# Row transposes behind one up chunk, power summed behind three gathered sums in place of four

## The edit

On VectorE the fourth gathered sum (s = 3) is no longer done ahead of `pw` (the power, sum of the two squares); it is done after the lo part of `pT`, right ahead of the fifth. On TensorE the transposes of the next tile's `x2n` come after one chunk of the up product in place of two; three chunks follow them. Nothing is added or left out.

```diff
                 if has(r, u, 1):
                     upto(dve, "acc0_done", r, u, 1)
-                    for s in range(0, 4):
+                    for s in range(0, 3):
                         gather_sum(r, u, s)
                 if has(r, u, 2):
                     ...
                     V.tensor_tensor(pT[:, 1].rearrange("p c h -> p (c h)"), tr[:, 0],
                                     pT[:, 0].rearrange("p c h -> p (c h)"), ALU.subtract).then_inc(S["pT_lo"], 1)
                 if has(r, u, 1):
+                    gather_sum(r, u, 3)
                     gather_sum(r, u, 4)
...
                 if has(r, u, 0):
                     lora_up(range(ROW_AT, RC)).then_inc(S["acc_done"], 1)
-            TURN_AT, BACK_AT, ROW_AT = 2, 4, 2
+            TURN_AT, BACK_AT, ROW_AT = 2, 4, 1
             steps(pe, step)
```

## The program it belongs to

```python
h = tok(log_dt, Lambda, x, 1024)             # 64 x 128 rows of 1024: a sum of 64 damped waves each
y = layernorm(h)
f = rfft(y); corr = irfft(f * conj(f))       # autocorrelation of each row
weights, delay = top_k(corr, 6)              # 6 = int(log(1024))
h = h + sum_k softmax(weights)[k] * roll(y, -delay[k])
z = layernorm(h)                             # per tile z: [128, 1024]
base  = einsum('bsi,oi->bso', z, W_org)
q     = einsum('bi,ki->bk', z.mean(axis=1), Wq)
coef  = softmax(einsum('bk,ek->be', q, lora_keys) / sqrt(128))       # 8 experts
down  = einsum('bsi,eir->bser', z, lora_down)                        # 8 x 64 ranks
h = h + base + einsum('be,bser,ero->bso', coef, down, lora_up)
```

## The kernel as it stood

| what | before |
|---|---|
| time, median of 3 runs | 2181.74 us |
| profiled execution | 2181.88 us, span 2180.1 us |
| TensorE matmuls, busy | 1877.9 us (86%) |
| TensorE weight loads, busy (beside the matmuls) | 1064.8 us (49%) |
| VectorE busy | 1678.8 us (77%) |
| ScalarE busy | 1149.3 us (53%) |
| GpSimd busy | 622.1 us (29%) |
| chain that ended last | PE 33%, DVE 28%, issue 13%, ACT 7%, DVEq 6% |
| granted TensorE clock, mean | 0.969 |

### One profiled run, no edit

The page is one execution under the profiler, slowest core; times in us unless marked ns, Lnnn a source line. Parts: engine busy times, 40 slices in busy tenths (PEclk is TensorE's granted clock), DMA queues, the critical chain, the costliest instruction groups (busy, mean ns, idle before and its releaser), DMA issues.

```text
span 2180.1 us, 33425 instructions
## 1 busy us (share of the span) xinstructions
PE 1877.9 (86%) x10132; PEld 1064.8 (49%) x10132; DVE 1678.8 (77%) x3392; ACT 1149.3 (53%) x3291; POOL 622.1 (29%) x787
## 2 busy tenths in 40 slices
PE   0477624999999999999999999999999999999998
PEld 0355412555555555555555555555555555555554
DVE  8999738777777777877777777778777777777773
ACT  6799854455544544544555445445545554454432
POOL 3000033333333233333333332333333333333320
PEclk9988856999999999999999999999999999999999
DMA  5377775666666565666566665656666666665642
GB/s 216 88 221 229 213 240 160 202 200 210 211 197 195 191 205 197 209 212 199 198 209 212 197 196 191 203 199 207 212 201 197 208 212 198 195 196 199 200 158 78
DMA packets 253192, 428.37 MB, mean 196 GB/s; under 512 B 145392, under 2 KB 145776, under 8 KB 253040
## 3 DMA queue, kind: packets, MB, share of 16 engines
q1 hardware_dynamic: 207088, 260.29, 36.6%
q0 software_dynamic: 46080, 167.79, 24.1%
HBM read 260.25 MB, written 134.22 MB: 181 GB/s over the span
## 4 chain that ended last, share of the span: by engine, by line
PE 33%; DVE 28%; issue 13%; ACT 7%; DVEq 6%; DMA 1%; ACTq 0%; SPq 0%
PE acc L1115 23%; DVE part_sum L972 14%; ACT xT L930 6%; PE fe L1140 4%; DVE evn L994 4%; PE tr L1146 3%; DVE fo L999 2%; DVE xT L1089 2%; DVEq L996 2%; DVE pw L1014 2%; DVE x L984 2%; DVEq L990 2%; PE acc L1123 1%; PE hps L1108 1%; DVEq L1004 1%
## 5 line engine op out<-in xcount | busy, mean ns | idle before, releaser
L1115 PE MATMUL acc<-w,xT 128*128 128x512 f16 x3072 | 694.0, 379 | 0.0
L1115 PEld LDWEIGHTS acc<-w,xT 128*128 128x128 f16 x3072 | 300.4, 98 | 321.9
L831 POOL DMA_INDIRECT gb<-k_twice,lag x320 | 307.0, 959 | 187.0 <-DVEq L1059 107.9
L1123 PE MATMUL acc<-u,hT 128*128 128x512 f16 x1536 | 352.2, 379 | 0.0
L1108 PE MATMUL hps<-d,xT 128*128 128x512 f16 x1536 | 343.5, 380 | 0.0
L972 DVE SCALAR_TENSOR_TENSOR part_sum<-gb,wfac,part_sum 128x1024 f32<-128x1024 f32 x256 | 328.6, 1283 | 14.4
L817 POOL TENSOR_TENSOR n<-c,mhalf 128x1 f32<-128x1 f32 x64 | 36.6, 572 | 843.8 <-DVEq L962 843.8
L1089 DVE TENSOR_TENSOR xT<-tr,xT 128x512 f16<-128x512 f32 x128 | 88.5, 692 | 235.7 <-ACT xT L930 235.7
L930 ACT ACTIVATE xT<-tr 128x128 f16<-128x128 f32 x512 | 133.6, 293 | 212.1 <-issue 201.5
L1108 PEld LDWEIGHTS hps<-d,xT 128*128 128x128 f16 x1536 | 151.3, 101 | 167.7 <-issue 2.4
L1123 PEld LDWEIGHTS acc<-u,hT 128*128 128x128 f16 x1536 | 150.2, 98 | 167.1
(11 more groups left out here) (191 smaller groups left out, 2787.2 us busy)
## 6 DMA issues: line engine op xcount, KB each, us to landing
k_twice<-kt SPq DMA_DIRECT2D x128, 512.0 KB, 3.7
k_rows<-kst SPq DMA_DIRECT2D x64, 512.0 KB, 6.2
kt<-k_rows SPq DMA_DIRECT2D x64, 512.0 KB, 7.8
kb<-k_rows SPq DMA_DIRECT2D x64, 512.0 KB, 7.4
out<-x SPq DMA_DIRECT2D x64, 512.0 KB, 8.3
gb<-k_twice,lag POOLq DMA_INDIRECT x320, 6.5
wa<-in_w_re SPq DMA_DIRECT2D x16, 256.0 KB, 2.8
wb<-in_w_im SPq DMA_DIRECT2D x16, 256.0 KB, 3.0
```

What stands on the lines that cost most here:

```text
L831: G.indirect_dma_start(gb[:, s], None, twice[u % 2], bass.IndirectOffsetOnAxis(ap=lag[:, s:s + 1], axis=0)).then_inc(gathered[s], 16)
L1115: m = mm(acc[:, o], x[:, a, c], w16[:, b, c, o * 512:(o + 1) * 512], start=c == 0 and (a, b) == (0, 0), stop=False, skip_group_check=True)
L1123: m = mm(acc[:, o], hT[:, a, c], u16[:, b, c, o * 512:(o + 1) * 512], start=False, stop=c == RC - 1 and a == 1, skip_group_check=True)
```

## Expected

TensorE was taken to bound the loop, working without a gap except for two waits per step, 90 us in all. The forecast was 2181.7 - 90 + 5 for small new waits, about 2096 us, range 2086 to 2122.

## Measured

New time over old: 0.9637, so faster.

The changed kernel took 2103.14 us (median of 4 runs, 2102.8 to 2104.01) against 2182.51 us before in the same comparison: ratio 0.9637, 95% interval 0.962 to 0.9653, 79.4 us less.

The account below looks back on a forecast made before the run.

Parts of the forecast that it names:

- the wait ahead of the mean's matmul: TensorE's wait for the mean's input after the up product, 57.4 us over 59 steps; the 0.97 us wait should nearly vanish.
- the wait ahead of the power's transposes: TensorE's wait for the power, 32.6 us over 60 steps; 0.54 us should go whole, with about 0.6 us to spare.
- 90 us is also the most that the change can give: Both TensorE waits in the loop together, 1.51 us a step, taken as the upper limit since no work is added or removed.
- What was moved: Fourth sum delays x2 up to 1.34 us, transposes want x2n about 1.4 us earlier; 3.1 us slack against 2.7; 5 us allowed.
- the lo parts of `xT`: VectorE's idle ahead of them, 3.6 us a step, takes the moved sum as well, but little of it remains.
- The strongest way to the other side: Lags 1.34 us later land gathered rows late; VectorE stalls ahead of the power, some 0.2 us a step, about 2195 us.

## Looking back

### Why the time was forecast about right, and where the prediction was wrong

The forecast was 2096 us, between 2086 and 2122; the changed kernel took 2103.1. Two errors in it worked against each other, so that the number came this near is in part luck: the wait ahead of the mean's matmul gave more than the 57 us credited to it, and the wait ahead of the power's transposes gave nothing of its 33 us.

**The main cause, forecast rightly, its size too small.** Row transposes one up chunk earlier let ScalarE and VectorE make the next tile's parts while eighteen matmuls run in place of twelve, and TensorE no longer waits ahead of the mean's matmul. With the transposes alone moved, the kernel took 2104.3 us, so nearly all of the 79.4 us come from this one line. The prediction took 0.97 us a step for that wait, 57 us in all, from the list of waits. It was 1.22: by the starts of the matmuls the gap ahead of the mean closed by 1.13 us, and the mean's own matmuls, with their weight load no longer exposed, went on 0.09 us sooner (0.14 us from start to the next start in place of 0.23). 1.22 us over some 60 steps is 73 us of the 79. The end of a matmul is modelled later in the list than the next start shows it, so the list gave too little here.

**The step that failed: the wait for the power was to go whole, "with about 0.6 us to spare".** It stayed: 31.2 us in the changed kernel against 32.6 before. The prediction subtracted one sum (1.34 us) from VectorE's time ahead of the power and kept everything else at its old length. But the moved sum also delays, in VectorE's order, `x2` and the lags found behind it, and with them the issue of the gathers on GpSimd; and the earlier transposes bring `xn`, the rows that both folds read, forward against the gathers. Before, the last gather's issue ended 1.24 us ahead of the end of `xn` (a mean over some 50 steps, like the next figures). It ended 0.07 us behind it with the transposes alone moved, 0.22 us with the sum alone moved, and 1.51 us with both. So GpSimd's fold of the odd part, which had started as soon as its rows came and 0.48 us ahead of VectorE's even fold, now waits for the fifth gather's issue and starts 0.57 us behind the even fold's start. Both folds read two inputs from SBUF, and the even one does not end until GpSimd's is done: it ends 0.55 to 0.57 us behind it in both traces, and took 2.31 us in place of 1.33. Against the kernel with only the transposes moved (1.00 us) that is 1.31 us more, as much as the sum that was moved away (1.34). So the moved sum gained nothing clear beside the earlier transposes (2103.1 us with both, 2104.3 with the transposes alone).

Two runs that change GpSimd's order alone show that this kept the wait. With the fifth gather issued behind GpSimd's fold the even fold took 1.18 us, the gap ahead of the power fell from 0.71 to 0.02 us a step, and the kernel took 2062.1 us. With GpSimd's fold made to wait for the even one, that took 0.69 us, and the kernel 2061.4 us. The squares and the gathered rows were in time in both. The moved sum is worth 46 us by itself (2136.6 us with it alone): there GpSimd's fold still starts 0.33 us ahead of the even one, which took 1.47 us.

The Trainium skill, "SBUF — State Buffer", section "SBUF: two separate sides", says that GpSimd and VectorE share a pair of SBUF ports, that a VectorE instruction with two SBUF inputs and a GpSimd instruction that reads SBUF exclude each other on it for a whole instruction, and that the one that starts first gets it. The exclusion agrees with the trace: the even fold ends some 0.55 us behind the odd one in nearly every step. By the recorded starts the order does not: in the loop of the changed kernel the even fold is recorded 0.49 to 0.61 us ahead of the odd one (1209.60 and 1210.09 in the step shown) and still loses; only in the four steps where it was recorded 0.65 us or more ahead did it keep its 0.69 us. The measurement decides: two recorded starts half a microsecond apart do not tell which of the two goes first. Where in that half microsecond GpSimd takes the ports was not measured.

**"90 us is also the most that the change can give."** Wrong as a bound, because the list of waits gave too little for both gaps (0.97 and 0.54 us a step): by the starts of the matmuls they together were near 2 us a step (28.53 to 26.57), and the run with GpSimd's fold behind the even one, whose TensorE and VectorE order is that of the change, gained 121 us.

**What was moved.** The prediction set 2.7 us of use (a sum of 1.34 us that makes `x2n` later, and transposes some 1.4 us earlier) against the 3.1 us by which `x2n` lay ready ahead of its transposes. This was reckoned wrongly too, to no harm. Only 1.3 us were used, all of it by the earlier transposes: on average the slack is 3.12 us before and with the sum alone moved, 1.82 us with the transposes alone, 1.83 us with both. Against TensorE the sum made `x2n` no later, since before the change it was ScalarE that held it up. Its scale `n` was ready at 1207.73 in the kernel before, but ScalarE was still at work on the statistics of another tile and started `x2n` at 1209.23; on average 1.50 us lay between them:

```profile
1207.54 0.19 POOL L819 TENSOR_TENSOR n<-c,n 128x1 f32<-128x1 f32 x1
...
1209.03 0.29 ACT L848 ACTIVATE c<-rows,eps 128x1 f32<-128x1 f32 x1
```

In the changed kernel `n` is ready at 1199.99 and `x2n` starts at 1200.04, 0.05 us behind on average, as with the sum alone moved:

```profile
1199.80 0.19 POOL L819 TENSOR_TENSOR n<-c,n 128x1 f32<-128x1 f32 x1
1199.84 0.29 ACT L848 ACTIVATE c<-rows,eps 128x1 f32<-128x1 f32 x1
```

That the lo parts of `xT` would wait less was foreseen: VectorE's idle time ahead of them was 213.6 us before, 136.7 with the transposes alone and 51.2 with both.

**The strongest way to the other side.** The prediction feared that lags found later would make the gathered rows land too late for the sums. The lags were found later, but on average the rows still lay 2 us and more ahead of their sums. It was the late issue on GpSimd, which pushed its fold back, and not the late landing, that cost time.

### What to carry to other kernels

Work moved off one engine's path shifts the start of everything that it feeds, on other engines too; before crediting a wait as closed, list which instructions will now run beside each other that did not before, above all VectorE's with two SBUF inputs beside GpSimd's. Two parts of a change that each remove a wait need not add up: here 78 and 46 us alone gave 79 together, until one reordering on GpSimd gave back another 41. And size a TensorE gap by the starts of matmuls on both sides, since the list of waits runs on modelled ends.

### What the runs showed of the hardware that was not expected

VectorE's even fold of 511 float32 columns takes 0.69 us alone; beside GpSimd's fold it ends some 0.55 us after that one's end, even where it is recorded up to 0.61 us ahead of it, so it took up to 2.4 us. With a recorded lead of 0.65 us or more it kept its 0.69 us in the changed kernel. The issue of an indirect gather (0.94 us on GpSimd) did not hold it back: it kept its 0.69 us with the issue running from 0.36 us before its start to 0.58 us after its start.
